# Linear attention and a feed-forward layer on one core: the second tile's numerators issued in front of the third scores

**Profile.** How to read it: one execution, slowest core, us unless ns; L and a number is a source line. 1 busy time by engine, 2 the same in 40 slices (tenths; PEclk the granted TensorE clock), 3 DMA queues, 4 the chain that set the end, 5 groups by cost and what they waited for, 6 DMA issues and landing times.

```text
span 184.8 us, 8639 instructions
## 1 busy us (share of the span) xinstructions
PE 168.2 (91%) x3637; PEld 123.9 (67%) x3637; DVE 144.6 (78%) x380; ACT 134.8 (73%) x323; POOL 118.7 (64%) x212
## 2 busy tenths in 40 slices
PE   5997888889899999989998999989999998898980
PEld 4854757664588649856686668855887567756870
DVE  6649997979987997788788888789597959767124
ACT  2669958686888989779876988698977941625751
POOL 5225453266754599369966798469835993895882
PEclk9999999999999999999999999999999999999996
DMA  4895000000000001000010001000010002000103
GB/s 111 219 246 162 7 5 2 4 4 4 5 4 4 4 5 34 26 5 4 4 57 4 4 4 61 2 4 4 7 61 4 4 0 62 4 4 0 57 4 114
DMA packets 8076, 6.06 MB, mean 33 GB/s; under 512 B 347, under 2 KB 7014, under 8 KB 8038
## 3 DMA queue, kind: packets, MB, share of 16 engines
q1 hardware_dynamic: 8016, 5.51, 10.6%
q10 hardware_dynamic: 22, 0.01, 0.0%
HBM read 3.41 MB, written 2.10 MB: 30 GB/s over the span
## 4 chain that ended last, share of the span: by engine, by line
PE 46%; POOL 24%; DVE 11%; issue 10%; ACT 7%; POOLq 1%; DVEq 0%; ACTq 0%
PE bank_a L1182 6%; PE bank_s L1097 5%; POOL tr L418 4%; PE bank_b L1170 4%; PE bank_a L1170 4%; PE bank_o L1125 4%; PE bank_s L961 3%; POOL qkcum L431 3%; PE bank_c L1139 2%; POOL w_out L446 2%; DVE sm L756 2%; POOL r_t L398 2%; DVE t L835 2%; POOL res L424 2%; POOL o_sb L452 2%
## 5 line engine op out<-in xcount | busy, mean ns | idle before, releaser
L756 DVE TENSOR_TENSOR sm<-bank_s,causal 128x1024 f32<-128x1024 f32 x32 | 38.7, 1208 | 4.8 <-PE bank_s L1097 4.8
L1182 PE MATMUL bank_a<-w2c,act_h 128*128 128x128 f32 x224 | 27.6, 276 | 0.8 <-ACT act_h L606 0.8
L1182 PEld LDWEIGHTS bank_a<-w2c,act_h 128*128 128x128 f32 x224 | 26.1, 192 | 1.9 <-ACT act_h L606 1.6
L1125 PE MATMUL bank_o<-sm,vtwo 128*32 128x64 f32 x1024 | 24.1, 220 | 0.2 <-issue 0.2
L1097 PE MATMUL bank_s<-qm,kT 32*64 32x128 f32 x1024 | 22.5, 279 | 2.0 <-DVE kT L764 1.0
L1125 PEld LDWEIGHTS bank_o<-sm,vtwo 128*32 128x32 f32 x1024 | 18.6, 110 | 3.3 <-issue 2.6
L1097 PEld LDWEIGHTS bank_s<-qm,kT 32*64 32x64 f32 x1024 | 15.7, 131 | 5.6 <-DVE qm L791 1.6
L431 POOL TENSOR_TENSOR qkcum<-qT,kcum 128x512 f32<-128x512 f32 x8 | 10.2, 1280 | 12.9 <-DVE kcum L772 9.2
L418 POOL TENSOR_SCALAR tr<-t,r_t,nb_t 128x128 f32<-128x128 f32 x32 | 17.7, 563 | 0.4 <-POOL nb_t L411 0.2
L592 ACT ACTIVATE z<-t,r_t 128x128 f32<-128x128 f32 x32 | 10.3, 390 | 9.4 <-POOL r_t L398 9.4
L395 POOL TENSOR_SCALAR ve_t<-mv_t 128x4 f32<-128x4 f32 (+1 forms) x9 | 3.5, 387 | 21.2 <-DVE mv_t L730 21.1
(11 more groups left out here) (166 smaller groups left out, 439.9 us busy)
## 6 DMA issues: line engine op xcount, KB each, us to landing
y<-o_sb SPq DMA_DIRECT2D x7, 256.0 KB, 2.4
x_all<-L_attn_x SPq DMA_DIRECT2D x3, 256.0 KB, 2.9
q_sb<-L_ffn_fc_q SPq DMA_DIRECT2D x2, 256.0 KB, 5.2
s_row<-L_ffn_fc_scales SPq DMA_DIRECT2D x2, 256.0 KB, 7.2
y<-o_sb SPq DMA_DIRECT2D x2, 128.0 KB, 1.9
w_raw<-L_attn_Wk SPq DMA_DIRECT2D x1, 64.0 KB, 2.6
w_raw<-L_attn_Wq SPq DMA_DIRECT2D x1, 64.0 KB, 2.5
w_raw<-L_attn_Wv SPq DMA_DIRECT2D x1, 64.0 KB, 2.6
```

What stands on the lines that cost most here:

```text
L756: nc.vector.tensor_tensor(sm[c % 2][:].rearrange("p g b q -> p g (b q)"), bank_s[:].rearrange("p (g j) q -> p g (j q)", g=QUADS)[:, :, 0:B ...
L1125: last = nc.tensor.matmul(bank_o[32 * g:32 * g + 32, queries], slot(vtwo[:, G % 2, half, :], i, c, g), sm[c % 2][:, g, 2 * half + i, :], s ...
L1182: last = nc.tensor.matmul(fc2_bank(U)[:, tile(c)], act_h[:, i, tile(c)], w2c[:, i, :], start=i == 0, stop=i == FB - 1)
```

**Starting point.**

| what | value |
|---|---|
| median of 3 runs | 186.79 us |
| profiled execution, its own time | 186.63 us |
| span of the profiled execution | 184.8 us |
| PE (matmul) busy | 168.2 us, 91% |
| DVE (VectorE) busy | 144.6 us, 78% |
| ACT (ScalarE) busy | 134.8 us, 73% |
| POOL (GpSimd) busy | 118.7 us, 64% |
| granted TensorE clock, mean | 0.992 |
| chain that ended last, by engine | PE 46%, POOL 24%, DVE 11%, issue 10%, ACT 7% |

**Task.**

```python
q, k = elu(x_n @ Wq.T + bq) + 1, elu(x_n @ Wk.T + bk) + 1      # x_n = layernorm(x), 16 heads of 8
v = x_n @ Wv.T + bv
for each chunk of 128 tokens of a sequence:
    scores = where(lower_triangle, q k^T, 0)
    num = scores v + q S                                        # S: sum of k^T v of the chunks before
    den = sum(q * (cumsum(k) + z))
    out = num / den
x = x + layernorm(out @ Wo.T + bo)
h = layernorm(x) * gamma + beta
x = x + layernorm(... x + 0.5 * (silu(h @ w1 + b1) @ w2 + b2) ...)
```

**Change tried.** In the loop's iterations from n = 2 on, `numerators(n, 1)` is issued directly behind `numerators(n, 0)`, in front of `scores(n, 2)`. Before, it stood behind `transpose_z(n - 1)`, in front of `scores(n, 3)`. The iteration n = 1 and the last group, which has its own code behind the loop, keep their order. The programs of the other engines are the same.

```diff
                 numerators(n, 0)
+                if n >= 2:
+                    numerators(n, 1)
                 scores(n, 2)
                 if n >= 2:
                     project_q(n + 1)
                     transpose_z(n - 1)
-                numerators(n, 1)
-                if n == 1:
+                else:
+                    numerators(n, 1)
                     widen_rden(n)
                 scores(n, 3)
```

**Effect.** Change in run time: +0.42%.

| | before | after |
|---|---|---|
| median, 20 runs each | 186.20 us | 187.00 us |
| range of the runs | 185.81 to 187.02 us | 186.63 to 188.18 us |
| ratio | | 1.0042 (1.0029 to 1.0056) |
| profiled execution, its own time | 186.63 us | 188.18 us |
| span of the profiled execution | 184.8 us | 186.5 us |

What follows compares the result with a forecast made beforehand. The prediction took two rings of nearly equal pace as the bound: TensorE's own sequence, and queries through GpSimd and ScalarE to z and back. Terms of 1.0 and 0.8 us, trimmed to +1.6, gave 188.4 us, between 187.4 and 189.2 us.

Steps and rivals of the forecast that it cites:

- The path of the delay: On VectorE: third scores, their mask, cumulative sum and query projection come 0.81 us later, delaying the next group's first scores.
- The delay, forecast as the 0.81 us: Length of the second numerators on TensorE, 141.65 to 142.46 us, taken as the lateness passed to VectorE.
- The middle groups, 0.25 us in each: Per group, 0.81 us less VectorE gaps of 0.33 and 0.23 us leaves 0.25 us, reaching the next scores in full.
- the two rings: TensorE's own sequence, and queries through GpSimd and ScalarE to z and back; claimed to run at nearly the same pace.
- what TensorE gains at its stalls for z it loses again at qm: Filling TensorE's z stalls, 1.8 us in three groups, only brings it earlier to the same wait before the next scores.
- the forecast's way to the other side: If VectorE's row has more slack, z stalls of 1.8 us are saved, ending about 185.0 us; chance of faster 0.07.
- The same 0.25 us in four groups: The 0.25 us left over on VectorE's row, counted in four groups of the loop: 1.0 us.
- 0.2 us taken off: Early groups may have wider gaps, so the sum of 1.8 us was lowered to +1.6 us.
- The loop's last group, the whole 0.81 us: In the loop's last group qT follows the scans at once, so with no gap the whole 0.81 us arrives.
- The absolute time: Whole kernel after the change: 188.4 us, between 187.4 and 189.2 us.
- The forecast's sum: Whole kernel: 1.0 us from four groups plus 0.8 us from the last, 1.8 us, lowered to +1.6 us.

**Why the prediction was right in direction and twice too large.**

(Group n is the iteration n of TensorE's loop, and its stage runs from its first scores to those of group n + 1. The change acts in groups 2 to 6. qT is the query activation and qm the spread queries, both by VectorE; z are ScalarE's normalised rows, which TensorE transposes.)

The main cause of the measured outcome is VectorE's row from the third mask over the cumulative sum, qT and the fourth mask to qm, for which TensorE's next first scores wait. In groups 2 and 6 this row has no gap, and the change lengthens these groups by 0.53 and 0.55 us. With the change in group 2 alone the kernel took 1.0027 times the time before, in group 6 alone 1.0032. In groups 3, 4 and 5 the change pays instead, 0.51 us together, and confined to these three groups the kernel ran in 0.9959 of the time. The reason is that these groups are paced by the ring through GpSimd, ScalarE and qT, 20.20 us a round before and 20.09 us after, while the loop over TensorE and VectorE takes 19.46 us before and 20.01 us after where nothing else holds it (group 6). A delay on the shorter of the two loops costs nothing until it is the longer one.

Two inputs of qT come later by the change: the cumulative sum behind the third mask, and the query projection through ScalarE. With only the projection delayed, group 6 grew by 0.67 us, so that one is enough. A kernel with only the third scores delayed was not run.

- **The path of the delay, that the third scores, their mask and the query projection come later, and that VectorE hands this on to the next group's first scores: right.** TensorE's stalls for qm rose from 0.3 to 2.1 us. With the numerators issued behind the query projection instead, which leaves scores and projection in place, the kernel took 0.9975 of the time before.
- **The delay, forecast as the 0.81 us that the second numerators take: mis-sized.** It was read as the distance from one matmul group's first start to the next one's (141.65 to 142.46 us). The third mask moved by 0.68 us in its stage.
- **The middle groups, 0.25 us in each: this is the step that failed.** The forecast took 0.81 us less two gaps in VectorE's row, 0.33 us before qT and 0.23 us before the fourth mask, and said the rest "reaches the next scores in full" because TensorE already waited 0.20 us for qm. That 0.20 us stood on a row of the weight loader (PEld). The matmuls themselves came right behind the denominators and waited for nothing: in group 4 qm was ready at 106.14 us, and they started at 106.39 us. So there were three pieces of room, 0.33, 0.23 and 0.20 us, against a delay of 0.68 us. The room was larger, and nothing was left over. The first two alone took up the 0.68 us: qT came 0.36 us closer to the third mask and the fourth mask 0.31 us closer to qT, a little more than the idle times printed, because VectorE's back-to-back operations overlap slightly at their ends. In group 4 qm starts 18.55 us into the stage both before and after. The forecast named the two rings, but then priced the delay on one of them as if the other gave no room. Yet the trace before had the room: the loop over TensorE and VectorE took 19.46 us in group 6 and the stages of groups 4 and 5 took 20.20 us, so 0.74 us were free in each, more than the delay of 0.68 us.
- **That what TensorE gains at its stalls for z it loses again at qm: half right.** The stalls for z fell from 1.9 to 0.7 us, and those for qm rose by more. But groups 3, 4 and 5 were left with a gain of 0.30, 0.11 and 0.10 us where a loss of 0.25 us each was forecast. Of this 0.51 us, 0.22 us is the ring's own shortening over three rounds; a shift of 0.05 us in a stage also occurs between traces of unchanged code. The other 0.29 us comes once and not in each group: the distance from GpSimd's `qkcum` to the next first scores, which grew from 2.59 to 2.89 us over these groups before, now stays at 2.45 us. This is also why the forecast's way to the other side, all 1.8 us of z stalls saved, was not open here: confined to groups 3 to 5, the change took 1.7 us of these stalls away and shortened the stages by 0.67 us.
- **The same 0.25 us in four groups, with 0.2 us taken off because early groups may have wider gaps: wrong in kind.** The forecast treated groups 2 to 5 as one kind. Group 2 had no z stall to fill and no gap in VectorE's row; its 20.02 us became 20.55 us. Only group 3 had a wider gap, 0.55 us before qT. The rows before qT in each group's timeline would have shown that group 2 belongs with group 6.
- **The loop's last group, the whole 0.81 us: right mechanism, mis-sized.** It measured 0.55 us. The delay was 0.68 us to begin with, and the scores before had started 0.18 us after qm was ready, behind the denominators, where they now start 0.05 us after it.
- **The absolute time.** The forecast started from 186.79 us, the median of three runs. Over twenty the kernel before has a median of 186.20 us, so 0.59 us of the distance between 188.4 and 187.00 us lie in the start, and 0.8 us in the change.

The forecast's sum was +1.0 and +0.8 us, cut to +1.6. With the measured terms it is +0.53 - 0.51 + 0.55 = +0.57 us in the trace, and +0.8 us in the medians. The direction came out right, but not by the forecast's weights: of its 1.8 us, 0.75 us stood on groups 3 to 5, which gained, and 0.25 us on group 2, which cost 0.53 us.

The Trainium skill, page "Perfetto Trace Analysis", advises under Optimization Strategies to keep the matmul engine busy and, when it idles for other engines, to optimize those that block the critical path. No run here made such an engine faster. What the traces add is that filling TensorE's idle time is worth less than its length: with the change confined to groups 3 to 5, 1.7 us of z stalls went, the stages became 0.67 us shorter, and 1.0 us came back as waits for VectorE.

**What to carry to other kernels.**

Work that is pulled forward to fill a stall also pushes back what it overtakes. Cost both, and follow the pushed work to the next wait of the filled engine, counting every gap on the way. Do this for each group of a pipelined loop separately: the first and the last of the changed iterations lacked the stalls and gaps of the middle ones, and the same edit cost 0.5 us in each of them and paid in the middle. Where two loops between engines run side by side, compare their lengths first. A delay on the shorter one is free up to the difference, and a stall filled on it pays little, because the longer one sets the pace. Of the places tried in all five groups, the best was behind the query projection, which feeds another engine, and in front of the stall (0.9975 of the time). To use that place in groups 3 to 5 only was not tried. Before a wait is taken as TensorE's, look whether it stands on the matmul or only on the weight load.

**What was not expected of the hardware.**

GpSimd's four operations of `tr` and VectorE's spreading of the queries run side by side, and their durations differ with how far apart they start. Group 4 of the kernel before:

```profile
104.74 1.40 DVE L791 TENSOR_SCALAR qm<-qT,jmask 128x512 f32<-128x512 f32 x3
104.78 2.39 POOL L418 TENSOR_SCALAR tr<-t,r_t,nb_t 128x128 f32<-128x128 f32 x4
```

and of the changed kernel:

```profile
106.04 1.49 DVE L791 TENSOR_SCALAR qm<-qT,jmask 128x512 f32<-128x512 f32 x3
...
106.40 2.32 POOL L418 TENSOR_SCALAR tr<-t,r_t,nb_t 128x128 f32<-128x128 f32 x4
```

When VectorE starts 0.36 us ahead instead of 0.04 us, GpSimd is 0.07 us quicker and VectorE 0.09 us slower. In between, 0.18 us ahead (group 6 with the numerators behind the query projection), the two take 2.31 and 1.32 us. GpSimd lies in the ring that sets the middle groups, so its 0.07 us would be part of why they run at 20.1 us and no longer at 20.2 us. With the change confined to groups 3 to 5 the pair measured 1.48 and 2.31 us, and with the change in group 6 alone, so with group 4 in the old order, 1.40 and 2.38 us in group 4. The Trainium skill, page "GPSIMD Engine Reference", section Specifications, says that GpSimd shares its SBUF interfaces with VectorE and that they contend when VectorE's instruction is in a 2-port mode or has two SBUF inputs. These rows, with changes of 0.07 and 0.09 us, would fit contention, but no run here isolates it or shows whether the spreading of the queries is of either kind.
